# Ten stack transfers behind the second packing, and a reordered cross stage, in a fused decoder layer

### What does this kernel compute?

```python
x = _layernorm(x + _L0_attn_ref(x, w_qkv, b_qkv, w_proj, b_proj))
x = _layernorm(x + _L0_xattn_ref(x, ctx_1024, ctx_1024, w_q, w_k, w_v, w_o))
x = _layernorm(x + _L0_ffn_ref(x, k0, k1, k2, s0, s1, s2))
# self:  softmax(where(causal, q @ k.T * scale, -inf)) @ v, then @ w_proj + b_proj
# cross: softmax(q @ k.T * scale) @ v, then @ w_o
# ffn:   h = [x, -x]; h = s0 * h @ W0; relu * 2; s1 * h @ W1; relu * 2; s2 * h @ W2
```

### What was edited?

The second packing is issued by SyncE instead of ScalarE, after the zero row and the first two stack transfers; the other ten stack transfers follow it. On VectorE one `relu_low` is moved ahead of `self_output_low(i, 0)`, the cross stage is written out with each inverse nearer to its sum, and `self_max` 3 to 6 move. On TensorE the banks of the transposed probabilities are swapped, the next element's scores move among the blocks of layer 1, and the seventh score stands ahead of the first part of layer 2.

```diff
-            return 7 if (3 * g + c) % 2 else 1
+            return 1 if (3 * g + c) % 2 else 7
@@ SyncE
+            def output_packed(i, m):
+                sp.wait_ge(a_o, nth(i, 2, m + 1))
+                sp.dma_start(s_c[:, m, :], o_raw[1::2, 2 * m:2 * m + 2, :]).then_inc(s_packed[m], 16)
+                sp.dma_start(o_c[:, m, :], o_raw[0::2, 2 * m:2 * m + 2, :]).then_inc(o_packed[m], 16)
-            def query_stacks(j):
+            def query_stacks_begin(j):
...
-                for e in range(2):
-                    for r in (64 * e, 64 * e + HD):
-                        sp.dma_start(q_st[r:r + HD, :, :].bitcast(F32), qk_h[:, e, :].bitcast(F32)).then_inc(q_stacked, 16)
+                for r in (0, HD):
+                    sp.dma_start(q_st[r:r + HD, :, :].bitcast(F32), qk_h[:, 0, :].bitcast(F32)).then_inc(q_stacked, 16)
+            def query_stacks_end(j):
+                for r in (64, 64 + HD):
+                    sp.dma_start(q_st[r:r + HD, :, :].bitcast(F32), qk_h[:, 1, :].bitcast(F32)).then_inc(q_stacked, 16)
                 sp.wait_ge(d_qk, nth(j, 4, 2))
...
+                output_packed(i, 0)
+                if more:
+                    query_stacks_begin(i + 1)
+                output_packed(i, 1)
+                if more:
+                    query_stacks_end(i + 1)
                     key_stacks(i + 1)
@@ ScalarE, self_output
-                if m == 1:
-                    act.wait_ge(a_o, nth(i, 2, 2))
-                    act.dma_start(s_c[:, 1, :], o_raw[1::2, 2:4, :]).then_inc(s_packed[1], 16)
-                    act.dma_start(o_c[:, 1, :], o_raw[0::2, 2:4, :]).then_inc(o_packed[1], 16)
@@ VectorE
+                    relu_low(1, r0_h, r0_l, a_r0, d_r0, f, 3)
                 self_output_low(i, 0)
-                if not first:
-                    relu_low(1, r0_h, r0_l, a_r0, d_r0, f, 3)
...
-                for t in range(2, KX):
-                    cross_low(i, t)
-                    cross_inverse(i, t - 2)
-                    cross_sum(i, t - 1)
-                    if t == 4 and more:
-                        self_max(i + 1, 3)
-                    if t == KX - 2:
-                        cross_probs_low(i, 0, 0)
+                cross_low(i, 2)
+                cross_inverse(i, 0)
+                cross_sum(i, 1)
+                cross_low(i, 3)
+                cross_inverse(i, 1)
+                cross_sum(i, 2)
+                cross_inverse(i, 2)
+                cross_low(i, 4)
+                cross_sum(i, 3)
+                cross_inverse(i, 3)
+                cross_low(i, 5)
+                cross_sum(i, 4)
+                cross_low(i, 6)
+                cross_inverse(i, 4)
...
                 cross_probs_low(i, 0, 2)
                 if more:
-                    self_max(i + 1, 4)
+                    self_max(i + 1, 3)
                 cross_probs_low(i, 1, 0)
                 cross_probs_low(i, 1, 1)
+                if more:
+                    self_max(i + 1, 4)
                 if not first:
                     relu_low(0, r1_h, r1_l, a_r1, d_r1, f, 2)
                 cross_probs_low(i, 1, 2)
+                if more:
+                    self_max(i + 1, 5)
...
                 layer_norm_stats(1, x2, i)
                 if more:
-                    self_max(i + 1, 5)
+                    self_max(i + 1, 6)
                 layer_norm_apply(1, x2, x2, d_x2, i)
-                if more:
-                    self_max(i + 1, 6)
@@ TensorE
-                if unit == 0:
+                if unit == 1:
                     pe.wait_ge(a_e2, nth(i, KX, 6))
...
-                filler2(0)
                 if f is not None:
                     scores_by_query(i, 7)
+                filler2(0)
...
-                layer1_until(f, Z_XT, 20)
+                layer1_until(f, Z_XT, 21)
...
-                next_scores(4)
                 cross_transposes(i, 1, 0)
                 cross_transposes(i, 1, 1)
-                layer1_until(f, 20, 24)
+                next_scores(4)
+                layer1_until(f, 21, 24)
                 cross_output(i, 1, 0)
                 cross_transposes(i, 1, 2)
                 cross_output(i, 1, 1)
+                next_scores(5)
                 cross_output(i, 1, 2)
                 if more:
                     transposed_max(i + 1, 0)
-                layer1_until(f, 24, 26)
-                next_scores(5)
-                layer1_until(f, 26, 30)
+                layer1_until(f, 24, 28)
                 next_scores(6)
-                layer1_until(f, 30, 32)
+                layer1_until(f, 28, 32)
```

More of the change, by code:

```diff
@@ L378, in attention @@
                 stack_max(i, 1)
-                sp.wait_ge(a_o, nth(i, 2, 1))
-                sp.dma_start(s_c[:, 0, :], o_raw[1::2, 0:2, :]).then_inc(s_packed[0], 16)
-                sp.dma_start(o_c[:, 0, :], o_raw[0::2, 0:2, :]).then_inc(o_packed[0], 16)
+                output_packed(i, 0)
                 if more:
-                    query_stacks(i + 1)
+                    query_stacks_begin(i + 1)
+                output_packed(i, 1)
+                if more:
+                    query_stacks_end(i + 1)
                     key_stacks(i + 1)
@@ L429, in _ @@
                         sp.wait_ge(zero_saved, 16)
-                        query_stacks(0)
+                        query_stacks_begin(0)
+                        query_stacks_end(0)
                         key_stacks(0)
@@ L963, in attention @@
                 cross_sum(i, 0)
-                for t in range(2, KX):
-                    cross_low(i, t)
-                    cross_inverse(i, t - 2)
-                    cross_sum(i, t - 1)
-                    if t == 4 and more:
-                        self_max(i + 1, 3)
-                    if t == KX - 2:
-                        cross_probs_low(i, 0, 0)
-                cross_inverse(i, KX - 2)
+                cross_low(i, 2)
[12 more added lines that the diff above has]
+                cross_inverse(i, 4)
+                cross_sum(i, 5)
+                cross_low(i, 7)
+                cross_inverse(i, 5)
+                cross_probs_low(i, 0, 0)
+                cross_sum(i, 6)
+                cross_inverse(i, 6)
                 cross_probs_low(i, 0, 1)
-                cross_sum(i, KX - 1)
-                cross_inverse(i, KX - 1)
+                cross_sum(i, 7)
+                cross_inverse(i, 7)
                 cross_probs_low(i, 0, 2)
                 if more:
-                    self_max(i + 1, 4)
+                    self_max(i + 1, 3)
                 cross_probs_low(i, 1, 0)
                 cross_probs_low(i, 1, 1)
+                if more:
+                    self_max(i + 1, 4)
                 if not first:
```

### What does the profiler show before the change?

One profiled execution on the slowest core, in us unless ns is written; L12 is line 12 of the kernel. 1 busy time (PEld: TensorE's weight loads), 2 busy tenths in 40 slices (PEclk: granted clock), 3 DMA queues, 4 the chain that ended last, 5 costly groups with the idle time before them and its releaser, 6 DMA issues.

```text
span 2398.5 us, 54646 instructions
## 1 busy us (share of the span) xinstructions
PE 2163.4 (90%) x18572; PEld 1882.6 (78%) x18572; DVE 1474.0 (61%) x4548; ACT 1119.1 (47%) x2568; POOL 687.1 (29%) x847
## 2 busy tenths in 40 slices
PE   7998689999999999999999999999999999999997
PEld 6887577777887787787887778787778877877876
DVE  4454466666666666666666666666666666666664
ACT  5544344444544454444454445444444444444442
POOL 2000232323333333222333333323233333332231
PEclk9999799999999999999999999999999999999999
DMA  8988334443233333433223323333332333343310
GB/s 253 294 273 228 63 68 72 71 71 59 57 56 71 46 65 71 71 71 71 58 57 58 71 43 67 71 71 71 71 61 54 58 70 48 62 71 71 71 40 10
DMA packets 205156, 196.57 MB, mean 82 GB/s; under 512 B 50131, under 2 KB 184307, under 8 KB 205043
## 3 DMA queue, kind: packets, MB, share of 16 engines
q1 hardware_dynamic: 195892, 187.54, 36.4%
q10 hardware_dynamic: 9216, 8.39, 3.2%
HBM read 69.37 MB, written 58.87 MB: 53 GB/s over the span
## 4 chain that ended last, share of the span: by engine, by line
PE 63%; DVE 13%; DMA 9%; issue 7%; ACT 5%; POOL 1%; DVEq 1%; SPq 1%; ACTq 0%; POOLq 0%
PE ps L1173 12%; PE ps L1355 10%; DMA q<-q 7%; PE ps L1213 4%; PE ps L1214 4%; PE ps L1321 4%; PE ps L1264 3%; PE ps L1249 3%; DVE junk L845 3%; PE ps L1224 3%; PE ps L1339 3%; PE ps L1182 2%; PE ps L1154 2%; PE ps L1225 2%; PE ps L1238 2%
## 5 line engine op out<-in xcount | busy, mean ns | idle before, releaser
L1213 PE MATMUL ps<-r_h,w 128*128 128x256 f16 x2048 | 482.9, 281 | 11.1 <-DVE r_l L831 11.1
L1214 PE MATMUL ps<-r_l,w 128*128 128x256 f16 x2048 | 480.0, 280 | 0.0
L845 DVE CUSTOM_DVE_ANT_0 junk<-ps,causal 128x128 bf16<-128x128 f32 (+1 forms) x1024 | 327.1, 355 | 171.4 <-PE ps L1238 158.4
L487 POOL TENSOR_SCALAR_AFFINE_SELECT probs<-probs 128x512 f32<-128x512 f32 x256 | 163.4, 638 | 494.8 <-ACT probs L638 493.1
L613 ACT ACTIVATE p2r<-ps,low 128x77 f32<-128x77 f32 x1024 | 242.3, 341 | 73.3 <-DVE low L884 73.1
L501 POOL TENSOR_TENSOR p<-p2r,inv 128x308 f32<-128x308 f32 x256 | 195.9, 784 | 268.2 <-DVE inv L895 264.6
L576 ACT ACTIVATE r_h<-ps 128x512 f16<-128x512 f32 x256 | 151.9, 593 | 242.1 <-PE ps L1214 183.1
L1213 PEld LDWEIGHTS ps<-r_h,w 128*128 128x128 f16 x2048 | 206.2, 101 | 56.0 <-DVE r_l L831 17.7
L638 ACT ACTIVATE probs<-ps 128x768 f32<-128x768 f32 x256 | 204.2, 812 | 94.7 <-PE ps L1249 94.5
L1355 PE MATMUL ps<-vo_h,p2t 128*128 128x256 f32 (+1 forms) x1280 | 234.4, 290 | 8.3 <-DVE p2t L902 8.2
L511 POOL TENSOR_SCALAR var_eps<-mv 128x2 f32<-128x2 f32 x96 | 20.9, 217 | 743.9 <-DVE mv L820 743.9
(11 more groups left out here) (145 smaller groups left out, 4797.7 us busy)
## 6 DMA issues: line engine op xcount, KB each, us to landing
vo_scratch<-vo_out SPq DMA_DIRECT2D x80, 448.0 KB, 4.3
vo<-vo_scratch SPq DMA_DIRECT2D x64, 512.0 KB
q_st<-p2t SPq DMA_DIRECT2D x192, 128.0 KB
k_bd<-p2t SPq DMA_DIRECT2D x192, 128.0 KB, 8.3
k_bd<-k_scratch SPq DMA_DIRECT2D x64, 154.0 KB, 3.6
x_in<-in_x SPq DMA_DIRECT2D x32, 256.0 KB, 2.7
q<-q SPq DMA_DIRECT2D x64, 128.0 KB, 2.1
q<-q ACTq DMA_DIRECT2D x64, 128.0 KB, 5.4
```

The source lines that it names most:

```text
L845: dve.tensor_tensor_reduce(out=junk[:, e, b * P:b * P + width], in0=ps[:, bank + b, e * width:(e + 1) * width], in1=causal[:, (1 - b) * P: ...
L1213: pe.matmul(dst, w1[:, kk, m * P:(m + 1) * P], r0_h[:, kk, :], start=kk == 0, stop=False)
L1214: last = pe.matmul(dst, w1[:, kk, m * P:(m + 1) * P], r0_l[:, kk, :], start=False, stop=kk == KF - 1)
```

### What were the times without the change?

| | us |
|---|---|
| median of 3 runs | 2406.23 (2404.63 to 2408.46) |
| profiled execution, its own time | 2400.21 |
| span of its profile | 2398.5 |
| TensorE matmul busy | 2163.4 (90%) |
| VectorE busy | 1474.0 (61%) |
| ScalarE busy | 1119.1 (47%) |
| GpSimd busy | 687.1 (29%) |
| `q<-q` packing, issue to landing, SyncE queue | 2.1 |
| `q<-q` packing, issue to landing, ScalarE queue | 5.4 |
| `k_bd<-p2t` stack, issue to landing | 8.3 |

### What did the forecast say?

TensorE, busy 90% of the span, was taken to set the pace. Packing 0.5, cross stage 1 and element's end 0.3 us make 1.8 us in each of 31 elements, 56 us: 2350 us, range 2295 to 2395.

### What happened to the run time?

Run time went down by 2.6%.

The changed kernel took 2342.27 us (2340.96 to 2345.11, 4 runs) against 2405.62 us before: ratio 0.9736, 95% interval 0.972 to 0.9753. That is 63 us less, 2.0 us in each of the 31 repeated elements. The profiled execution's span fell from 2398.5 to 2339.8 us, TensorE's busy share rose from 90% to 92%, and its mean granted clock fell from 0.978 to 0.971.

A forecast was written before the change was run, and what follows sets the result against it.

The forecast's parts named there:

- the packing: Second self-output packing ahead of ten stack transfers: of 4.3 us, 2.0 remain without the low clock, nothing with it; 0.5 taken.
- the reordering: Cross stage and element's end: 1 us and perhaps 0.3 us, together 1.3 us saved an element.
- The packing lands early and the projection starts earlier: Self-attention output: packing lands in about 2 us instead of 6.59, projection starts about 1.6 us earlier, at 1131.7.
- The low clock costs 2.4 us in each element before: Stretch behind the projection's wait: granted clock 0.76, matmuls 0.21 us instead of 0.11, an estimated 2.4 us more each element.
- The held-back transfers end near 1137.8, so the next score starts 2 us earlier: Next element's first score: needs all stacks, ending near 1137.8; it started at 1139.85 before, so 2.0 us remain.
- The new wait of about 2 us: Before the next element's first score: TensorE arrives at about 1135.5 and waits about 2 us for the stacks.
- The low clock behind the new wait: Behind the next element's first score: the new wait may lower the clock again, leaving nothing of the 4.3 us.
- The cross stage gains 1 us by inverses behind their sums, another bank and a later `self_max` 3: Before the first transpose of the probabilities: TensorE stood 1.24 us; these moves should take away 1 us an element.
- The element's end gives perhaps 0.3 us: Element's end: self maxima 5 and 6 placed earlier save perhaps 0.3 us an element.

### Why the prediction held in its sum and missed in its parts

**The main cause.** The kernel got 63 us faster (2405.6 to 2342.3 us) because of the new order of the work in the cross stage and at the element's end, and in spite of the packing move. With the second packing put back behind the stack transfers and all else of the change kept, the kernel took 2321.7 us against 2403.4 us: 82 us of gain. The packing move then took 20.5 us back; made alone on the kernel before, it cost 47 us (2450.3 us). There the low clock also came at the 1.2 us wait before the first transposes of the cross stage, a wait that the reordering takes away; the stretch behind that wait grew by 0.7 us an element, and in the changed kernel it did not grow. Of the reordering, the cross stage alone brought 57 us (2347.6 us), the element's end alone 50 us (2354.8 us). They add up to 107 and not to 82 us: 3.4 and 2.5 us an element in the traces. Of the missing 0.9 us, 0.8 us lie between the projection and the next element's first score: the cross stage alone made this stretch 0.3 us longer, the end alone 0.7 us shorter, both together 0.4 us longer. It goes with the low clock, which the end alone nearly got rid of (3 low stretches in some 26 elements) and both together did not (19). One `relu_low` moved on VectorE is in neither of these two and was not tested alone; TensorE's waits for its neighbours are the same with it as without (2.2 us before the projection, 0.3 us for layer 1's input).

**The sum.** Forecast were 56 us and 2350 us; measured 63 us and 2342 us, well inside the range of 2295 to 2395. But the packing was forecast at 0.5 us an element of gain and is 0.5 us of loss in the traces, and the reordering at 1.3 us and is 2.5 us. Two misses of opposite sign met, so that the sum came out this near is in part luck.

**The packing lands early and the projection starts earlier: right.** Forecast were 1.6 us, measured 1.85 us (7.53 instead of 9.38 us after the second self output), and the wait before the projection fell from 2.2 to 0.8 us.

**The low clock costs 2.4 us in each element before: wrong in both numbers.** The prediction read it from one element. Of 21 middle elements of the kernel before, 11 had a low stretch there and 10 did not. From the projection to the next score it took 6.55 us in the element that was read and 4.92 us in one at full speed, so 1.6 us where it falls and 0.8 us an element on the mean.

**The held-back transfers end near 1137.8, so the next score starts 2 us earlier: wrong.** This is the step that turned the packing's gain into a loss. The prediction put the end of the stack transfers before the change at 1136.3, and no row shows that. The last was issued at 1128.8, and the view of that line gives its landing:

```profile
DMA to landing us min/median/max: 9.1/9.2/9.2
```

So it landed at 1138.0, 14.2 us after the copy of the self output began. Held back, the last was issued at 1107.31 and landed at 1114.76, 15.2 us after that copy. The change moved the last landing later by 1.0 us, and there was no room for it. The next score at 1139.85, from which the 2 us were counted, belonged to an element at the low clock. In the elements at full speed the score started 14.2 to 14.4 us after the copy, 0.1 to 0.3 us behind the last landing, so without the low clock TensorE came hardly later than the stacks. Over 21 elements the score stayed where it was, 15.1 us after the copy before and 15.2 us after. The new wait of about 2 us was forecast and is 2.5 us.

**The low clock behind the new wait: seen, and priced too low.** The prediction said that the clock may fall again and took a middle. In the changed kernel it fell in 22 of some 26 elements, 14 before, and the stretch behind the next score grew from 5.49 to 6.39 us. The Trainium skill, "TensorE: Matmul & The Clock Gate", section "HAM oscillation — how this bites in real kernels", describes a like pattern: a wait for DMA between short bursts of matmuls, after each of which the next burst starts at the low clock. The traces agree in kind, though the bursts here are long and the low clock came behind most of the waits of 2.5 us and not behind all. With four key stack transfers left out, so that the scores lack their low terms, the wait was gone, no low stretch was left, and the kernel took 2224.0 us, 118 us less than the changed one. That 3.6 us of 3.8 us an element are the wait and its clock is read from the trace (2.72 and 0.89 us). Against the kernel with the packing put back it is 98 us less, all of it between the copy and the next score (12.45 instead of 15.5 us); how much of this the early packing gives and how much the fewer transfers, no run separates.

**The cross stage gains 1 us by inverses behind their sums, another bank and a later `self_max` 3: right in kind, too small.** The inverses and the bank alone gave 7 us (2396.1 us). The first transposes came 1.4 us earlier, but the second group shares its bank with a score whose exponential was late behind `self_max` 3, and TensorE waited 1.26 us there instead. With `self_max` 3 and 4 and the fourth score moved as well, the wait was gone and the kernel took 2347.6 us, in the trace 1.7 us less in each element. The prediction named `self_max` 3 as part of this and put 1 us on it all, a round figure below the 1.24 us that TensorE stood there. The stretch up to the first transposes lost 1.4 us, the one behind them 0.6 us more, and 0.3 us went back to the low clock.

**The element's end gives perhaps 0.3 us: right in kind, far too small.** Alone it gave 1.7 us an element. The prediction put 0.3 us on it without a row. One element of the kernel before shows what TensorE stood there (timeline, score 6 and layer 2):

```profile
1171.79 0.39 PE L1237 MATMUL ps<-k_bd,q_st 128*128 128x256 f32 x1 [0.28 <-DVE row_max L845]
...
1174.71 0.28 PE L1224 MATMUL ps<-w,r_h 128*128 128x256 f16 x1 [0.47 <-DVE r_l L831]
```

With the end moved both waits were gone, 0.75 us an element; the 0.3 us is near the first of them alone. The stretch from the last cross output to the self output lost 1.3 us, of which 0.36 us was work moved ahead; the 0.2 us left of it no view puts down to a wait. Another 0.7 us went with the rarer low clock behind the projection.

### What carries over to other kernels?

When an urgent transfer is moved ahead of a batch on one issuing engine, price the batch's last landing too. Add up the time for which the engine stands until the urgent data are ready (here 1.5 us), the issues behind it (here ten at 0.65 us) and the landing of the last, and compare the sum with the moment at which its reader, now earlier, will arrive. Take starts and waits from many elements and not from one: here the low clock hit every second element, and a forecast and an expectation that read one of these were both too good. Test a change of several parts with each part put back: here one part of it was a loss of 20 us inside a gain of 63 us. And a wait taken away at one unit is only gained if the next unit's operands are early too; look one step further along the chain before counting it.

### What did the runs show of the hardware?

- Issuing a transfer of 128 KB took SyncE 0.61 us, so ten in a row took 6.5 us, nearly as long as the landing of the last (7.45 us). The Trainium skill, "DMA: Bandwidth & Descriptors", section "Issuing engines are not separate DMA queues", says that starting DMAs on several engines saves only the time to issue them and that this is "usually small relative to the DMA itself". For one transfer the trace agrees (0.61 against 7.45 us), for a batch it does not. With the two packing transfers on ScalarE the last stack was issued 5.0 us after the copy of the self output began, with them on SyncE ahead of ten stacks 7.8 us. Of these 2.8 us, 1.3 us are the issues of the two packing transfers and 1.5 us the time for which SyncE stood waiting for the copy.
- A stack transfer landed faster when fewer were under way: 9.1 us from issue for the last one before, 7.4 us after, 5.2 us with four fewer an element. Of the key stacks and packings issued earlier, 7, 5 and 1 had then not landed. The median of all key stacks was 8.3, 6.6 and 5.1 us.
- The same wait of 2.2 us before the projection went with 14, 19 and 3 low stretches of the clock in three kernels that differ only elsewhere (the kernel before, the one with the packing put back, the one with the element's end alone). The length of the wait alone doesn't say whether the clock falls; what the rest of the element does counts too, and why the end alone all but freed it stays open.
